# Last batch of a fused attention and expert kernel: one weight chunk fetched to another buffer, fills in other steps, two query tiles moved in the prologue

### What does this kernel compute?

```
x = x + tanh(g_xattn) * attention(layernorm(x), ctx)   # 16 batches, x 224x512, ctx 750x512, 16 heads of 32
    q = (ln(x) @ Wq.T) * 32**-0.5; k = ctx @ Wk.T; v = ctx @ Wv.T
    o = (sigmoid(q k^T) v) @ Wo.T
x = x + tanh(g_ffn) * ffn(layernorm(x))                # 8 experts, two batches each
    h = gelu_tanh(tokens @ w1 + b1)                    # 512 -> 2048, in 8 chunks of 256
    y = h @ w2 + b2                                    # 2048 -> 512
```

### What was edited?

The second w1 chunk of the first expert is read into ctx_raw (free once the tokens' low parts are split) in place of k_stage. In the last batch the fills stand in other steps: the last two key tiles in steps 6 and 7, the x1 turns in 8 and 9, the statistics in 9, the output projection's second tile in 3; the half products run in steps 7 to 11. In the prologue the fills (9, "Q", 2) and (9, "Q", 3) stand ahead of (9, "S", 1); the first batch no longer has its query fills ("Q", 6) and ("Q", 7).

```diff
--- before.py
+++ after.py
@@ -67,16 +67,17 @@
             (8, "K", 7), (8, "V", 0), (9, "K", 8), (9, "K", 9), (9, "S", 0), (9, "Q", 1), (10, "K", 10), (10, "V", 1),
             (11, "K", 11), (11, "Q", 2), (11, "Q", 3)]
     FILL_FIRST = [(0, "K", 6), (1, "T", 0), (1, "T", 1), (2, "Q", 0), (3, "Q", 1), (4, "K", 7), (5, "K", 8), (6, "K", 9),
-                  (7, "V", 0), (8, "K", 10), (9, "K", 11), (9, "S", 1)]
-    FILL_0 = [(0, "Q", 6), (0, "Q", 7), (1, "K", 0), (1, "V", 7), (2, "K", 1), (2, "V", 2), (3, "K", 2),
-              (3, "V", 3), (4, "K", 3), (4, "V", 4), (5, "V", 5)] + [f for f in FILL if f[0] > 5]
-    FILL_LAST = [(0, "K", 0), (0, "K", 1), (1, "K", 2), (1, "O", 0), (1, "V", 2), (2, "K", 3), (2, "V", 3),
-                 (3, "K", 4), (3, "V", 4), (4, "V", 5), (5, "O", 1), (7, "K", 5), (8, "S", 0), (9, "U", 0), (10, "U", 1)]
+                  (7, "V", 0), (8, "K", 10), (9, "K", 11), (9, "Q", 2), (9, "Q", 3),
+                  (9, "S", 1)]
+    FILL_0 = [(0, "V", 7), (1, "K", 0), (1, "K", 1), (2, "V", 2), (3, "K", 2), (3, "V", 3), (4, "K", 3),
+              (4, "V", 4), (5, "V", 5)] + [f for f in FILL if f[0] > 5]
+    FILL_LAST = [(0, "K", 0), (0, "K", 1), (1, "K", 2), (1, "O", 0), (2, "K", 3), (2, "V", 2), (3, "O", 1),
+                 (3, "V", 3), (4, "V", 4), (5, "V", 5), (6, "K", 4), (7, "K", 5), (8, "U", 0), (9, "U", 1), (9, "S", 0)]
     K_FIRST = {i: n + 1 for n, i in enumerate(i for _, k, i in FILL_FIRST if k == "K")}
     BANK = {(k, i): g % 3 for g, (_, k, i) in enumerate(FILL)}
     BANK_FIRST = {(k, i): g % 3 for g, (_, k, i) in enumerate(FILL_FIRST)}
     BANK_0 = {(k, i): g % 3 for g, (_, k, i) in enumerate(FILL_0)}
-    BANK_BESIDE = {(k, i): g % 3 for g, (_, k, i) in enumerate(FILL_LAST)} | {("K", 5): 2, ("S", 0): 2, ("U", 0): 2, ("U", 1): 2}
+    BANK_BESIDE = {(k, i): g % 3 for g, (_, k, i) in enumerate(FILL_LAST)} | {("K", 4): 2, ("K", 5): 2, ("S", 0): 2, ("U", 0): 2, ("U", 1): 2}
     BANK_LAST = {("O", 0): 0, ("O", 1): 1, ("U", 0): 2, ("U", 1): 3, ("S", 0): 0}
 
 
@@ -88,7 +89,7 @@
     CTX_SPLITS = {5: 0, 6: 1, 7: 2}
 
 
-    HIDDEN_AT = {8: [(0, 0, 0), (0, 0, 1)], 9: [(0, 1, 0)], 10: [(0, 1, 1)], 11: [(1, 0, 0)], 12: [(1, 0, 1)]}
+    HIDDEN_AT = {7: [(0, 0, 0)], 8: [(0, 0, 1)], 9: [(0, 1, 0)], 10: [(0, 1, 1)], 11: [(1, 0, 0), (1, 0, 1)]}
 
     def known(b, value):
         return isinstance(b, int) and b == value
@@ -243,7 +244,7 @@
 
         def raw_of(e, m, c):
             if known(e, 0) and m == 1 and c < 2:
-                return x_raw[:, 0:HALF] if c == 0 else k_stage[:].rearrange("p r h s -> p (r h s)")[:, 0:HALF].bitcast(F32)
+                return x_raw[:, 0:HALF] if c == 0 else ctx_raw[:].rearrange("p r s -> p (r s)")[:, 0:HALF]
             if m == 1:
                 return v_flat[:, c % 2 * HALF:(c % 2 + 1) * HALF]
             return v_flat[:, 2 * HALF:3 * HALF] if c % 2 == 0 else probs_flat[:, 2 * SLOT:2 * SLOT + HALF]
@@ -429,8 +430,7 @@
                     alone(sp, s_x_lo, B - 1)
                     alone(sp, s_x1T_st, 16 * (B - 2))
                 if known(e, 0) and c == 1:
-                    for r in range(RING):
-                        alone(sp, s_k_st[r], 16 * 2 * B)
+                    alone(sp, s_xt_lo, 2)
                 if known(e, 0) and c > 1:
                     alone(sp, s_av, STEPS * B)
                 sp.dma_start(raw_of(e, 1, c), io["w1"][bass.ds(e, 1), c].rearrange("a p f -> p (a f)")
@@ -876,7 +876,7 @@
                             xt_hi(0)
                         if s == 5:
                             e_hi(0, 1, 0)
-                        if s == 8:
+                        if s == 7:
                             e_hi(0, 1, 1)
                         if s == 11:
                             gelu(0, 0)
```

### Where does the old version spend its time?

How to read it: one execution, slowest core, us unless ns; L and a number is a source line. 1 busy time by engine, 2 the same in 40 slices (tenths; PEclk the granted TensorE clock), 3 DMA queues, 4 the chain that set the end, 5 groups by cost and what they waited for, 6 DMA issues and landing times. The chain is left out here.

```text
span 1716.0 us, 32304 instructions
## 1 busy us (share of the span) xinstructions
PE 1690.3 (99%) x12525; PEld 1510.3 (88%) x12525; DVE 682.3 (40%) x1139; ACT 777.0 (45%) x975; POOL 210.2 (12%) x303
## 2 busy tenths in 40 slices
PE   8999999999999999999999996999999999999999
PEld 7888888888888888898888885899999999999998
DVE  5323322332332232233233223355556464555554
ACT  4545555545555545455455443434333333333332
POOL 1122122122122121122121120000000000000000
PEclk9999999999999999999999998999999999999999
DMA  7887687686687686787786683545263535435351
GB/s 243 232 235 206 186 236 202 180 236 196 190 237 201 193 237 201 199 230 190 202 233 190 197 226 101 159 139 191 104 206 107 183 130 165 154 117 186 101 175 59
DMA packets 199651, 315.53 MB, mean 184 GB/s; under 512 B 25368, under 2 KB 152672, under 8 KB 199520
## 3 DMA queue, kind: packets, MB, share of 16 engines
q1 hardware_dynamic: 176176, 236.05, 49.5%
q0 software_dynamic: 23344, 77.68, 13.0%
HBM read 235.06 MB, written 78.58 MB: 183 GB/s over the span
## 5 line engine op out<-in xcount | busy, mean ns | idle before, releaser
L795 ACT ACTIVATE probs<-scores_ps 125x1792 f32<-125x1792 f32 x192 | 320.4, 1669 | 152.4 <-PE scores_ps L602 122.4
L756 PE MATMUL scores_ps<-ctx_hl,wK 128*128 128x448 f32 x1536 | 316.7, 362 | 0.4 <-ACT st_row L826 0.4
L756 PEld LDWEIGHTS scores_ps<-ctx_hl,wK 128*128 128x128 f32 x1536 | 288.0, 188 | 20.4 <-issue 0.6
L570 PE MATMUL fill_ps<-ctx_hl,wK 128*128 128x250 f32 x2304 | 297.9, 281 | 1.0 <-DVE wK L955 1.0
L570 PEld LDWEIGHTS fill_ps<-ctx_hl,wK 128*128 128x128 f32 x2304 | 280.0, 189 | 7.0 <-issue 5.7
L570 PE MATMUL fill_ps<-wV,ctx_hl 128*125 128x512 f32 x1152 | 281.1, 395 | 0.0
L570 PEld LDWEIGHTS fill_ps<-wV,ctx_hl 128*125 128x125 f32 x1152 | 207.9, 185 | 46.6
L736 PE MATMUL fill_ps<-wQ,wV 128*128 128x448 f32 x1152 | 245.7, 368 | 0.4 <-DVE wV L1109 0.4
L529 POOL DMA_DIRECT2D k_scr<-k_stage x192 | 139.2, 725 | 792.1 <-DVE k_stage L1037 597.5
L736 PEld LDWEIGHTS fill_ps<-wQ,wV 128*128 128x128 f32 x1152 | 217.5, 189 | 18.1 <-DVE wV L1109 0.6
L602 PEld LDWEIGHTS scores_ps<-q_st,k_st 96*125 96x125 f32 x1536 | 191.9, 190 | 30.2 <-DMA k_st<-k_scr 13.9
(11 more groups left out here) (85 smaller groups left out, 1274.0 us busy)
## 6 DMA issues: line engine op xcount, KB each, us to landing
k_st<-k_scr SPq DMA_DIRECT2D x576, 125.0 KB, 3.8
v_sb<-w_in SPq DMA_DIRECT2D x94, 512.0 KB, 4.5
k_scr<-k_stage POOLq DMA_DIRECT2D x192, 250.0 KB, 4.7
ctx_raw<-ctxT_in SPq DMA_DIRECT2D x48, 500.0 KB, 5.7
q_st<-q_scr SPq DMA_DIRECT2D x192, 112.0 KB, 3.4
probs<-w_in SPq DMA_DIRECT2D x32, 512.0 KB, 3.8
x_res<-x_in SPq DMA_DIRECT2D x32, 448.0 KB, 4.3
q_scr<-q_stage POOLq DMA_DIRECT2D x64, 224.0 KB, 5.6
```

Of the source, the lines that this page charges most:

```text
L570: last = pe.matmul(out_, lhsT(kt, a), rhs(kt, c), start=(kt == 0 and t == 0), stop=(kt == KT - 1 and t == 2))
L756: last = pe.matmul(y_ps[:, dt, 0:T], w2[:, slot, a, k, dt * P:(dt + 1) * P], hid_hl[:, slot, d, k, :], start=(c == 0 and k == 0 and t == 0 ...
L795: nc.scalar.activation(probs[0:ST, s % VISIT], scores_ps[0:ST, :, 0:2 * L], ACT.Sigmoid, scale=SCALE).then_inc(s_probs, 1)
```

### How fast was the old version?

| what | us |
|---|---|
| median of 3 runs (lowest, highest) | 1717.65 (1716.29, 1717.78) |
| profiled execution: time, span | 1717.5, 1716.0 |
| TensorE busy | 1690.3 (99%) |
| granted TensorE clock over the span, in 1057.0:1072.4 and in 1072.4:1112.0 | 0.993, 0.65, 0.92 |
| TensorE's waits: keys gathered, statistics, all others named | 13.4 once, 3.3 once, 5.6 in all |
| one group of scores / sigmoid of it | 1.03 / 1.67 |
| half product of w1 (6 matmuls) / key fill / query fill / value fill | 1.4 / 1.5 / 1.25 / 2.85 |
| copy of one x1 turn (ScalarE) | 0.53 |
| issue of a key or query store (GpSimd queue) | 0.73 |
| last heads end; VectorE ends splitting oT | 1091.6; 1092.93 |

### Did it help?

The kernel needs nearly the same time, 0.45% less.

Measured: 1707.96 us median of 7 runs (1707.37 to 1713.69), against 1717.17 us for the kernel before (7 runs, 1716.29 to 1718.33). The ratio is 0.9955, 95% interval 0.9942 to 0.9968. The medians differ by 9.2 us; 12.5 were forecast (1705.1 us). To read the ranges one needs to know that two of the seven runs (1712.80 and 1713.69) lie some 5 us above the other five, and that such longer executions occur with the unchanged kernel too (7 of 17 in a later set).

The account below looks back on a forecast made before the run. TensorE, busy 99% of the span, was taken as the bound, so its idle time and poorly overlapped work count. 1717.65 less 12.0 (last batch) and 0.5 (prologue) gave 1705.1 us, range 1702.3 to 1708.3.

Parts of the forecast that it names:

- one fetch held a queue: Last batch: the second w1 chunk's fetch waits for every key tile's store; keys behind arrive 13.37 us late; that wait goes.
- The low clock after that wait: Last batch: slow scores (2.02 us for 1.11) and next twelve w1 products (4.73 for 2.60) go, 3 us together.
- What the last batch gives back: Last batch: 13.4 us saved up to the last scores, 12.0 us net after the bare splitting of oT.
- from the end of the last key fill to the last scores: Last batch: this stretch falls from 25.7 us to 12.3 us, about 9.5 of them full-speed work.
- from there to the output projection: Last batch: the half product moves ahead of the heads, so 1.45 us of splitting oT stand bare.
- The feared way to the other side: Last key tiles' gathers bring back the whole stall and the prologue loses 1.5 us: about 1719 us; slower given 0.01.
- The statistics' turn: Last batch: sharing step and bank with the second x1 turn, it waits for a sigmoid and a copy, some 2 us.
- The prologue, forecast 0.5 us ahead: Prologue: two query tiles (2.5 us) fill the 3.35 us wait for the statistics; 0.5 us gained after later keys.
- the later keys: Prologue: the third scores' keys, gathered behind a load awaiting the statistics' delayed store, come about 1.5 us later.
- the one key fill more ahead of them: First batch: a key fill of 1.5 us more stands before the third scores' keys.

### Why was the prediction wrong by 2.9 us?

The forecast was 1705.1 us, 12.0 us from the last batch and 0.5 from the prologue; the medians differ by 9.2.

**The main cause: one fetch held a queue.** The kernel before issued the fetch of the second w1 chunk from SyncE's queue, ahead of the keys' gathers, with a wait for the last key tile's store (issued at 1062.93). Everything behind stood still until 1066.10 us, and TensorE 13.37 us. SyncE's queue at that point, before and with the chunk's place and wait changed alone:

```profile
1066.10 0.35 SPq L436 DMA_DIRECT2D k_stage<-w_in  x1
1066.60 1.27 SPq L333 DMA_DIRECT2D k_st<-k_scr  x3
```

```profile
1046.38 0.35 SPq L435 DMA_DIRECT2D ctx_raw<-w_in  x1
```

With that alone changed, no scores of that batch waited for keys, and the stretch from the second scores of the last batch to the last output projection shrank by 13.8 us, from 68.28 to 54.45. That is the whole gain, and more than the full change kept of it (12.4). The scores that had waited did not need the last key tile: they started at 1059.08 there, ahead of its store at 1062.56. The forecast had this mechanism. The Trainium skill says of such a wait in DMA: Bandwidth & Descriptors, Anatomy of one DMA: "any semaphore wait happens on the issuing sequencer before dispatch". The trace of before agrees: the next gather went out at 1066.60, right behind the fetch, though the tile before the awaited one had been stored from 1041.72 on.

**The low clock after that wait, forecast to go:** it went. With the full change the granted clock in 1057.0 to 1072.4 us is 1.00 where it was 0.65, and the scores take 1.03 us for 2.02; with the place alone the twelve w1 products behind them take 2.67 us for 4.73.

**What the last batch gives back, forecast net 12.0 us:** 12.36 in the profile of the change, 12.3, 11.3 and 11.1 in those of three variants with the same last batch. This step held nearly term by term: from the end of the last key fill to the last scores it takes 11.9 us (12.3 forecast), from there to the output projection 1.2 us more than before (1.45 forecast). The feared way to the other side, the last keys gathered too late, did not come: no scores of that batch wait for keys. The statistics' turn waits 1.79 us for the copy of the second x1 turn (2 forecast), the output projection 1.40 us for the split heads (1.45 forecast). I had not seen that the first x1 turn would wait 0.75 us for the last key tile's split, which stands behind the moments on VectorE. These are costs of moving the fills and the half products: with the place alone the stretch takes 54.45 us, with the fills moved too 55.92 and 55.96, and in two other profiles 56.95 and 57.21, where the clock fell after the 1.79 us wait (in the second 0.66 over 5 us, and a group of scores at 1.86 us for 1.03).

**The prologue, forecast 0.5 us ahead: this step failed.** It is 2.8 us behind in the profile of the change; with only the two query tiles moved and the first batch's fills changed, the kernel took 1719.99 us against 1717.71 (ratio 1.0009, 95% interval 0.9995 to 1.0023), and the same stretch was 3.5 us longer than before in its profile. I had weighed the later keys (1.5 us) against the one key fill more ahead of them (1.5 us) and had no term for TensorE standing idle for those keys, nor for the clock after that wait; and as these two terms cancel, the 0.5 us had nothing behind it. What bounds TensorE there is not its work but the keys' arrival. The rows below show TensorE from the first scores on, in the kernel before (up to the third scores, then up to the fourth). Each row has the window, its length, busy us and instructions of TensorE, its weight loads, VectorE, ScalarE and GpSimd, then granted clock, DMA share and GB/s:

```profile
34.90:46.70 11.80, 11.72 (x65) 10.91 (x65) 2.64 (x5) 5.91 (x8) 2.79 (x4) 0.74 0.49 154
46.70:51.90 5.20, 5.20 (x34) 4.63 (x34) 2.55 (x4) 3.35 (x4) 1.36 (x2) 1.00 1.08 278
```

and in the changed kernel (first scores to the wait, the wait, and after it):

```profile
34.30:42.00 7.70, 7.66 (x53) 6.82 (x53) 0.58 (x2) 5.81 (x7) 2.78 (x4) 1.00 0.37 126
42.00:47.30 5.30, 0.02 (x1) 0.00 (x0) 1.60 (x2) 0.37 (x1) 0.00 (x0) 0.88 0.77 197
47.30:53.60 6.30, 6.25 (x20) 5.32 (x21) 2.33 (x4) 2.60 (x2) 1.46 (x2) 0.56 1.08 281
```

Before, TensorE was busy 11.72 of 11.8 us at a mean clock of 0.74, and the keys came just as it was done: the slow clock after the statistics' wait cost nothing, as there was time for it. (In another profile with the old prologue the scores there ran at full speed, 1.10 us for 1.99; TensorE then stood 1.27 us for the same keys, and the stretch took 28.37 us for 28.25.) After, the two query tiles are done earlier and at clock 1.00, TensorE has nothing left at 42.0 and stands 5.3 us, and now the low clock (0.56) falls on what comes after the keys, where each us counts. From the third scores' start to the fourth's the changed kernel takes 6.29 us; before it took 5.18 with a key fill of 1.4 us more in it. So 2.5 us of low clock are the missed term. The load on the DMA engines doesn't explain it: their share is 1.08 in both rows that start at the third scores, at a clock of 1.00 before and 0.56 after. The keys themselves came 1.65 us later (1.5 forecast), counted from where the prologue's last key fills start, and the extra fill was worth 1.4. 1.65 + 2.5 - 1.4 = 2.75, what the profile has. With the statistics' store put first, the keys came 1.0 us earlier after the first scores, and the wait fell to 4.35 us; with the keys gathered ahead of the statistics' load, the wait moved to the fourth scores, 5.24 us, and the clock fell after that. So the statistics' way through DRAM bounds the start of the first batch, by the keys or by the tokens, and filling TensorE's wait ahead of it moved the idle time to a worse place.

By the Trainium skill, TensorE: Matmul & The Clock Gate, Part 1, the half-rate clock is the default and activity lifts it. The rows agree: with TensorE standing for 5.3 us the granted clock falls from 1.00 to a mean of 0.88, the 6.3 us of work behind have 0.56, close to the lower level (1.2 GHz), and in the 5.1 us after those it is 1.00 again (2.4 GHz).

**The sum.** In the profiles 9.6 us were gained of the 12.5 forecast: 0.5 us not won and 2.76 lost in the prologue, less 0.36 more from the last batch, are the 2.9 missing. By the medians 3.3 are missing (9.2 gained); the time is only 2.9 us off because the kernel before measured 1717.17 us over seven runs where the forecast started from 1717.65. The time lies inside the stated range by the median (1708.3 at its top) and above it by the ratio of all runs (0.9955 of 1717.17 is 1709.4), which counts the two runs above 1712 us too.

What stays open: the stretches say that the moved fills and half products cost 1.5 to 2.8 us against the place alone, and the prologue part 2.7, but the times of these few runs resolve neither for certain. With the place alone the median was 1707.35 us, with the full change less its prologue part 1707.59, against 1707.96 for the full change. When the awaited keys come differs by over 1 us between profiles of the same prologue too: from the start of the prologue's last key fills, the third scores start after 18.02, 18.16 and 19.24 us with the old one, 19.67 and 20.00 with the new one.

### What carries over to other kernels?

Look for a transfer whose wait belongs to a later stage than the transfers behind it in the same queue: another buffer for it can be worth more than all reordering of compute. Before filling a wait of TensorE, ask what ends last a few steps on; if a transfer does, the work moved forward comes out as idle time there, and it must be counted with the low clock that follows, as slow work is free ahead of a bound and full price behind it. When one consumer of a late result is freed, look for the next that needs the same result: here the keys, then the tokens.

### What did the runs show of the hardware that I had not expected?

The expert part, the same instructions in every kernel, took 622.8 to 623.0 us in six profiles and 628.1 in one, at a granted clock of 1.00 in both. It isn't a wait: over 80 us of it, in the kernel before and the one with the place alone:

```profile
1170.00:1250.00 80.00, 80.00 (x399) 74.51 (x398) 44.89 (x50) 27.73 (x34) 0.56 (x1) 1.00 0.44 148
```

```profile
1155.80:1235.80 80.00, 80.00 (x395) 73.82 (x395) 43.77 (x49) 27.79 (x35) 0.56 (x1) 1.00 0.46 151
```

TensorE is busy all the time in both and runs 399 matmuls in one, 395 in the other. It is so over the whole part: from its second 100 us on, each 100 us have 497 or 498 matmuls before, and 493 or 494 in the longer one. The instructions are the same, and the unchanged kernel has runs 5 us longer than its others too, though none of those was profiled; what causes it, no run here shows.

The clock doesn't answer a wait of one length in one way. Before the prologue's first scores TensorE stood 3.35, 3.51 and 3.34 us in three profiles; the scores behind it took 1.99 us in the first two and 1.10 in the third, where the mean clock over the next 7.5 us was still 0.77. And a wait of 1.79 us in the last batch left it at 1.00 in two profiles and brought it down in two others. So a short wait has a price that differs from execution to execution: in the last batch about 1.1 us (57.21 and 56.95 against 55.92 and 55.96).
